# A six-layer transformer kernel: a row buffer for every pair in the routing, statistics in the decay layer, early add-backs in the tile phase

## The edit

In the routing every one of the four pairs has its own normed rows, so ScalarE waits for no scatter. The powers of all eight batches stand ahead of all scatters in GpSimd's program; `choose`, `exponent` and `ranks` of pairs 1 to 3 come after the loop over the batches. In the first routing the zeros that clear the sorted buffer lie where the last pair's rows go later, and seven of the eight pieces of expert weights are worked out on VectorE (four on GpSimd before). Mean and variance for the second routing are taken in the decay layer, behind each batch's addition to x. The add-backs of batches 0 to 3 are issued in the tile block, behind the stores of result tiles 40 and 48, and that block waits for them at its end; those of batches 4 to 7 stay in the layer that follows. The counter name NSLOT is now NTILE.

```diff
-                xn2 = carve(2 * PAIR * ROW).rearrange("p (r t c) -> p r t c", r=2, t=PAIR)
+                xn4 = carve(NPAIRS * PAIR * ROW).rearrange("p (r t c) -> p r t c", r=NPAIRS, t=PAIR)
...
-                mv2 = carve(2 * TPB * 2).rearrange("p (b t n) -> p b t n", b=2, t=TPB)
-                var2, rstd2, shift2 = (carve(2 * TPB).rearrange("p (b t) -> p b t", b=2) for _ in range(3))
+                rstd8, shift8 = (carve(NT).rearrange("p (b t) -> p b t", b=NBATCH) for _ in range(2))
...
-                zeros = carve(8 * ROW) if load else None
+                zeros = xn4[:, NPAIRS - 1, :, :].rearrange("p t c -> p (t c)")
...
-                        for n in range(2):
-                            sp.dma_start(sorted_dram.rearrange("(p n) c -> p n c", p=P)[:, 32 * n:32 * n + 32, :]
-                                         .rearrange("p (k j) c -> p k (j c)", j=8),
-                                         zeros.unsqueeze(1).broadcast_to([P, 4, 8 * ROW])).then_inc(load.cleared, 16)
+                        sp.dma_start(sorted_dram.rearrange("(p k j) c -> p k (j c)", p=P, j=8),
+                                     zeros.unsqueeze(1).broadcast_to([P, NTILE // 8, 8 * ROW])).then_inc(load.cleared, 16)
...
-                        pool.wait_ge(mv_ready, b + 1)
-                        pool.tensor_tensor(rstd2[:, b % 2, :], var2[:, b % 2, :], powers[:, 0:TPB],
+                        if load:
+                            pool.wait_ge(mv_ready, b + 1)
+                        pool.tensor_tensor(rstd8[:, b, :], var_all[:, b, :], powers[:, 0:TPB],
                                            ALU.pow).then_inc(rstd_ready, 1)
...
                         if load and r == 0:
-                            pool.wait_ge(load.cleared, 32)
+                            pool.wait_ge(load.cleared, 16)
...
                     for b in range(NBATCH):
                         rstd_of(b)
...
-                        if load and b >= 6:
+                    for r in range(NPAIRS):
+                        if load and r == NPAIRS - 1:
                             pool.wait_ge(load.wq_ready, 1)
-                            load.expert_weights(pool, 2 * b - 12)
-                            load.expert_weights(pool, 2 * b - 11)
-                        if b == 4 or b == 6:
-                            scatter(b // 2 - 2)
-                    scatter(2)
-                    scatter(3)
-                    pool.wait_ge(scattered[0], 256 * 1)
-                    pool.wait_ge(scattered[1], 256 * 1)
+                            load.expert_weights(pool, 6)
+                        scatter(r)
+                    pool.wait_ge(scattered, 16 * NT)
...
-                        if r >= 2:
-                            dve.wait_ge(scattered[r % 2], 128 * (r // 2))
-                        code = xn2[:, r % 2, :, C]
+                        code = xn4[:, r, :, C]
...
-                    for b in range(1, NBATCH + 3):
-                        if b < NBATCH:
-                            stats_of(b)
-                        if b <= NBATCH:
-                            shift_of(b - 1)
-                        if b % 2 == 1 and b >= 3:
-                            choose((b - 3) // 2)
-                        if b % 2 == 0 and b >= 4:
-                            place((b - 4) // 2)
-                        if load and b == NBATCH:
-                            for n in range(4, 6):
+                    if load:
+                        stats_of(0)
+                        stats_of(1)
+                    for b in range(NBATCH):
+                        shift_of(b)
+                        if load and b + 2 < NBATCH:
+                            stats_of(b + 2)
+                        if b == 4:
+                            choose(0)
+                    for r in range(NPAIRS):
+                        if r > 0:
+                            choose(r)
+                        place(r)
+                        if load:
+                            for n in ((), (0, 1), (2, 3), (4, 5, 7))[r]:
                                 load.expert_weights(dve, n)
-                    if load:
-                        for n in range(6, 8):
-                            load.expert_weights(dve, n)
 
                 @block.scalar
                 def _(act):
                     def normed(b):
                         act.wait_ge(shift_ready, b + 1)
-                        if b >= 4 and b % 2 == 0:
-                            act.wait_ge(scattered[pair_of(b)], 128 * (b // 4))
-                        if b >= 2:
-                            act.wait_ge(xnT_psum, b - 1)
+                        if load and b == NBATCH - 2:
+                            act.wait_ge(load.cleared, 16)
                         for t in range(TPB):
-                            act.activation(xn2[:, pair_of(b), b % 2 * TPB + t, 0:C], x_sb[:, b * TPB + t, :], ACT.Identity,
-                                           bias=shift2[:, b % 2, t:t + 1],
-                                           scale=rstd2[:, b % 2, t:t + 1]).then_inc(xn_ready, 1)
+                            act.activation(xn4[:, b // 2, b % 2 * TPB + t, 0:C], x_sb[:, b * TPB + t, :], ACT.Identity,
+                                           bias=shift8[:, b, t:t + 1],
+                                           scale=rstd8[:, b, t:t + 1]).then_inc(xn_ready, 1)
...
-                    for b in range(NBATCH + 2):
+                    for b in range(NBATCH + 1):
...
-                    for b in range(NBATCH + 2):
+                    for b in range(NBATCH + 1):
                         if b < NBATCH:
                             turn(b)
-                        if 1 <= b <= NBATCH:
+                        if b >= 1:
                             score(b - 1)
                             turn_logits(b - 1)
-                        if b % 2 == 1 and b >= 3:
-                            ranks((b - 3) // 2)
+                        if b == 5:
+                            ranks(0)
+                    for r in range(1, NPAIRS):
+                        ranks(r)
...
+                    for r in range(2):
+                        last_slot = pool.to_reg((40 + 8 * r) * P - 1)
+                        for n in range(4):
+                            pool.wait_ge(y_stored[n], 16 * (5 + r))
+                        for b in (2 * r, 2 * r + 1):
+                            add_back(pool, b, last_slot, added, 40 + 8 * r)
+                    pool.wait_ge(added, 16 * 4 * TPB)
+
+        def add_back(pool, b, last_slot, done, tiles=NTILE):
 
             for t in range(b * TPB, (b + 1) * TPB):
-                pool.indirect_dma_start(x_sb[:, t, :], None, result_dram,
+                pool.indirect_dma_start(x_sb[:, t, :], None, result_dram[0:tiles * P, :],
                                         bass.IndirectOffsetOnAxis(ap=slot_of[:, t:t + 1], axis=0),
                                         bounds_check=last_slot, oob_is_err=True, compute_op=ALU.add).then_inc(done, 16)
...
-                    last_slot = pool.to_reg(NSLOT * P - 1)
-                    add_back(pool, 0, last_slot, added[0])
-                    add_back(pool, 1, last_slot, added[1])
+                    last_slot = pool.to_reg(NTILE * P - 1)
                     norm_rstd(pool, 0, mv_ready, rstd_ready)
 
                     def body(b, i, n):
                         if n is not None:
-                            if n + 1 < NBATCH:
+                            if 4 <= n + 1 < NBATCH:
                                 add_back(pool, n + 1, last_slot, added[n + 1])
                             norm_rstd(pool, n, mv_ready, rstd_ready)
                         if b is not None:
@@ -861,13 +856,13 @@
...
-                    dve.wait_ge(added[0], 16 * TPB)
                     norm_stats(dve, 0, mv_ready, rstd_ready)
                     norm_apply(dve, 0, rstd_ready, xn_ready)
...
                     def body(b, i, n):
                         if n is not None:
-                            dve.wait_ge(added[n], 16 * TPB)
+                            if n >= 4:
+                                dve.wait_ge(added[n], 16 * TPB)
                             norm_stats(dve, n, mv_ready, rstd_ready)
...
                             xi = x_sb[:, bass.ds(i * TPB, TPB), :].rearrange("p t c -> p (t c)")
                             dve.tensor_tensor(xi, pb[:, 0:2, :].rearrange("p k t -> p (k t)"), xi,
                                               ALU.add).then_inc(x_added, 1)
+                            dve.drain()
+                            for t in range(TPB):
+                                dve.bn_stats(stats[:, t, :], x_sb[:, i * TPB + t, :])
+                            dve.drain()
+                            for t in range(TPB):
+                                dve.bn_aggr(mv_all[:, i, t, :], stats[:, t, :])
+                            dve.drain()
+                            dve.tensor_scalar(var_all[:, i, :], mv_all[:, i, :, 1], EPS, None, ALU.add)
...
```

(85 more changed lines are left out.)

3 lines of the change are left out of this document (removed).

## The computation

```python
# x: 8 batches of 512 tokens, 256 channels, f32
def ffn(x):                       # 32 experts, each token uses one
    logits = einsum('bsd,ed->bse', x, router_w)
    probs = softmax(logits)
    top1_w, top1_idx = max(probs), argmax(probs)
    w_q = clip(round(weight / 0.5), -1, 1) * scale[:, None]
    for e in range(32):           # mask_e: 256 x 256 of 0 and 1
        y = einsum('bsi,oi->bso', x, w_q * expert_masks[e])
        out = where(top1_idx == e, y * top1_w, out)
    return out
x = x + 0.5 * ffn(layernorm(x))
x = x + decay_attention(layernorm(x))   # linear attention, 16 heads, a scan over the tokens
x = x + 0.5 * ffn(layernorm(x))
x = x + 0.5 * causal_attention(layernorm(x))
x = x + full_attention(layernorm(x))
x = x + 0.5 * causal_attention(layernorm(x))
```

## The kernel as it stood

| | |
|---|---|
| median of 3 runs | 2186.62 us |
| profiled execution, its time / its span | 2186.8 us / 2184.9 us |
| first routing, last indirect DMA issued at | 139.92 us |
| decay layer, its first instruction at | 231.39 us |
| second routing, its first instruction at | 436.97 us |
| second tile block, its first fetch at | 560.29 us |
| attention layers, their first instruction at | 645.01 us |
| mean granted TensorE clock | 0.902 |

### One profiled run, no edit

How to read it: one execution, slowest core, us unless ns; L and a number is a source line. 1 busy time by engine, 2 the same in 40 slices (tenths; PEclk the granted TensorE clock), 3 DMA queues, 4 the chain that set the end, 5 groups by cost and what they waited for, 6 DMA issues and landing times.

```text
span 2184.9 us, 33991 instructions
## 1 busy us (share of the span) xinstructions
PE 1759.5 (81%) x13352; PEld 879.2 (40%) x13352; DVE 1244.1 (57%) x2038; ACT 835.1 (38%) x842; POOL 763.0 (35%) x792
## 2 busy tenths in 40 slices
PE   2329499832674688999987999999999999999986
PEld 1128255411562344455543333333233355555432
DVE  3344467543233655666675777777666566666630
ACT  2203122132221143444442555555455554444442
POOL 3560454123115244544442312222122144444433
PEclk9959799955797789999997999999899999999985
DMA  9327321001567446656653443344324456666611
GB/s 383 115 84 232 64 29 20 0 20 40 164 178 90 66 70 88 90 81 87 83 80 51 77 67 54 62 67 69 60 50 70 61 83 87 104 95 92 98 42 40
DMA packets 154077, 185.21 MB, mean 85 GB/s; under 512 B 22784, under 2 KB 124608, under 8 KB 151872
## 3 DMA queue, kind: packets, MB, share of 16 engines
q1 hardware_dynamic: 141632, 166.13, 40.4%
q0 software_dynamic: 12288, 16.92, 4.3%
HBM read 67.05 MB, written 38.86 MB: 48 GB/s over the span
## 4 chain that ended last, share of the span: by engine, by line
PE 52%; DVE 6%; POOL 3%; issue 3%; DMA 2%; DVEq 1%; ACT 1%; SPq 1%; POOLq 0%
PE pb L1086 13%; PE pb L1126 12%; PE pb L1103 8%; PE pb L1141 7%; PE pb L1151 5%; PE pb L1145 4%; DVE wdec L1258 4%; PE pb L1109 2%; DMA work<-recips 2%; POOL x_sb L674 2%; DVEq L126 1%; PE pb L1073 1%; ACT work L1234 1%; POOL work L1373 1%; SPq L1391 1%
## 5 line engine op out<-in xcount | busy, mean ns | idle before, releaser
L1258 DVE TENSOR_REDUCE wdec<-pb 128x2 f32<-128x1024 f32 (+2 forms) x640 | 635.4, 1010 | 356.6 <-PE pb L1109 184.6
L1234 ACT ACTIVATE work<-pb 128x2048 f32<-128x2048 f32 x320 | 546.0, 1706 | 461.9 <-PE pb L1086 461.9
L1086 PE MATMUL pb<-arena 17*128 17x512 f32 (+3 forms) x3072 | 355.5, 549 | 9.6 <-ACT work L1234 6.7
L1126 PE MATMUL pb<-work 128*32 128x512 f32 (+3 forms) x3072 | 329.5, 518 | 10.5 <-POOL work L1373 10.2
L1103 PE MATMUL pb<-arena 64*128 64x512 bf16 (+3 forms) x1536 | 254.0, 340 | 96.3 <-DVE wdec L1258 79.9
L1373 POOL TENSOR_SCALAR_AFFINE_SELECT work<-work 128x512 f32<-128x512 f32 x256 | 163.1, 655 | 318.1 <-ACT work L1234 318.0
L1362 POOL TENSOR_TENSOR work<-work 128x512 bf16<-128x512 f32 x96 | 114.6, 1200 | 405.8 <-DVE work L1269 405.8
L1103 PEld LDWEIGHTS pb<-arena 64*128 64x128 bf16 x1536 | 74.7, 94 | 386.0 <-DVE wdec L1258 254.0
L1086 PEld LDWEIGHTS pb<-arena 17*128 17x128 f32 x3072 | 132.3, 192 | 139.2 <-ACT work L1234 64.1
L474 PE MATMUL pb<-ident,work 128*128 128x128 f32 x128 | 33.3, 439 | 135.5 <-ACT work L435 135.3
L1341 POOL TENSOR_TENSOR work<-work 128x512 f32<-128x512 f32 x48 | 62.2, 1295 | 229.2 <-DMA work<-recips 229.2
(11 more groups left out here) (180 smaller groups left out, 2213.3 us busy)
## 6 DMA issues: line engine op xcount, KB each, us to landing
arena<-work SPq DMA_DIRECT2D x576, 128.0 KB, 4.7
work<-recips SPq DMA_DIRECT2D x96, 256.0 KB
work<-sorted_dram SPq DMA_DIRECT2D x64, 260.0 KB, 3.0
result_dram<-work SPq DMA_DIRECT2D x64, 256.0 KB, 2.2
sorted_dram<-work SPq DMA_DIRECT2D x2, 4160.0 KB
arena<-in_ffn_masks SPq DMA_DIRECT2D x8, 1024.0 KB, 29.4
x_sb<-in_x_in SPq DMA_DIRECT2D x8, 512.0 KB, 7.8
out_x<-x_sb SPq DMA_DIRECT2D x8, 512.0 KB, 3.5
```

What stands on the lines that cost most here:

```text
L1086: last = pe.matmul(pb[:, h, at:at + T - q0], k4[rows, i % 2, a, c * P:(c + 1) * P], q4[rows, i % 2, a, q0:T], start=True, stop=True)
L1126: last = pe.matmul(pb[32 * h:32 * h + 32, 6, q0:T], v_aug[:, i % 2, c, a % 2, e, :], probs[:, n % 2, h, at:at + T - q0], start=s == 0, sto ...
L1234: act.activation(probs[:, n % 2, :, 0:w], pb[:, 0:G, 0:w], ACT.Exp, scale=HD ** -0.5).then_inc(exp_done, 1)
L1258: last = dve.tensor_reduce(row_cols[:, :, i2, 4 * g + tt], pb[:, 4:6, at:at + w], AX_X, ALU.max)
```

## Expected

The prediction took no engine as full in either routing: scatters hold up the rows, and rows the logits. Its terms, -41 -40 -17 -10 +12 +7, sum to about -89 us, giving 2096 us, range 2076 to 2118.

## Measured

Change in run time: -4.2%.

The changed kernel took 2093.20 us, median of 5 runs (2088.74 to 2110.98), the kernel before 2185.08 us (5 runs, 2177.79 to 2191.69). The ratio is 0.9584, 95% interval 0.9552 to 0.9616: about 91 us less. The profiled execution of the changed kernel is the slowest of its five, 2111.0 us with a span of 2109.0, so single stages are told from the traces and the total from the runs.

What follows compares the result with a forecast made beforehand.

Steps and rivals of the forecast that it cites:

- 40 and 41: Routings: first to end near 100 instead of 140 us, 40 less; second's last scatter near 512 instead of 554, 41 less.
- batch 6: Second routing: ScalarE stood 19.14 us before this batch until scatters and a power ahead of it on GpSimd were through.
- forecast 17: Attention layers: first power 12 us earlier without eight add-backs ahead, and some 5 us from add-backs of batches 2 and 3.
- the 5 forecast for batches 2 and 3: Attention layers: some 5 us less from the add-backs of batches 2 and 3, besides the earlier first power.
- forecast 10: Decay layer: should start 10 us earlier, likewise without add-backs ahead.
- The forecast had 12: Tile blocks: each waits for sixteen add-backs, ending some 6 us past its old end, twice: 12 us more.
- 16 times 1.87: Tile blocks: sixteen add-backs of 1.87 us each that a block must wait for.
- all sixteen wait for tile 48: Tile blocks: all sixteen add-backs of 1.87 us stand behind tile 48, ending each block some 6 us later.
- 7 us more for the decay layer: Decay layer: statistics add about 2.2 us on VectorE per batch, counted as 0.6 us each and 2 at the end.
- forecast -89: Whole kernel: the sum -41 -40 -17 -10 +12 +7, about -89 us.
- The way to a slower kernel: Clearing and masks keep routing's length, gathers stretch both tile blocks by 15 us, VectorE limits decay: 2205 us; slower, chance 0.02.
- about 100: First routing: should end near 100 instead of 140 us, if the masks for the eight weight pieces have landed.

## Afterwards

### Why the prediction was right, and which step of it was off

**The main cause.** Both routings stood still in a ring of waits: rows waited for the scatters of two pairs before, powers stood behind scatters on GpSimd, and the choosing of the next pair stood behind both. With only the routing part of the change the kernel took 2111.24 us against 2184.89, a ratio of 0.9681 (0.9644 to 0.9719), and its two routings were 38.2 and 40.2 us shorter. In the full change they are 37.5 and 43.8 us shorter, 81 of some 91 us. The forecast, reckoned from the sequence of instructions that is left when no engine waits for a scatter, had 40 and 41.

**How the 43.8 us of the second routing divide.** Own row buffers alone brought it from 123.3 to 106.0 us. Powers ahead with two shared buffers brought it only to 116.4, with statistics already out of it, as ScalarE still stood 19.20 and 19.43 us for scatters. Own rows, powers ahead and moved statistics with the old loop order gave 93.7, and the new order 79.5. So the steps in this sequence are 17.3, 12.3 and 14.2 us, and none is half. The powers with the moved statistics bring 6.9 us while the rows are shared and 12.3 once each pair has its own: removing one wait shows the next. The new order without the other parts was not run.

**A wait was misread.** The forecast put the 19.14 us that ScalarE stood at 482.79 before "batch 6" and gave a power as one of its two causes. It was batch 4, the fifth, and its power had started at 459.15, long before. The 19.20 us that stayed when all powers stood ahead show that it was the shared row buffer alone. The sum did not rest on this, as it was made from the sequence that stays when all waits are gone, and that sequence came as forecast: positions of pair 0 as early as before (33.3 us into the routing, 34.2 before), then scatters back to back, the last at 73.5 us.

**Early add-backs: the gain near the forecast, the price mis-sized.** The add-backs of batches 0 to 3, sixteen indirect DMAs, were moved from the layer behind into the tile block. Of the four kernels with early and the four with late add-backs, the mean attention stage is 1523.1 against 1537.9 us, 14.8 less, with a scatter of 14 us within each four (forecast 17). The start of the stage shows it more clearly: the tenth of ScalarE's activations of 2048 elements there begins 157.7 to 163.3 us into the stage with early add-backs and 173.5 to 175.4 with late ones, 15.0 less in the mean. 12 of these are the first power, 6.7 instead of 18.5 us into the stage; the other 3 us stand against the 5 forecast for batches 2 and 3. The decay layer with its statistics out of it is 194.8 against 205.4 us in the mean, 10.6 less (forecast 10).

Against this stand the tile blocks: 93.4 against 85.6 and 93.6 against 85.0, 16.4 us more. The forecast had 12, as it let each block end some 6 us past its old end; it was 7.8 and 8.6. The sixteen add-backs set that end. In the second tile block of the changed kernel they are issued without a pause from 60.0 to 89.6 us after the first fetch, and the next block begins 4.5 us later, at 94.1. In all eight tile blocks with early add-backs the issue begins 56.9 to 60.1 us in, takes 29.6 or 29.7 us (the forecast's 16 times 1.87 is 29.9), and 4.5 to 5.9 us pass between its end and the next block. The forecast says nothing of this last piece, in which the last add-back lands and the barrier is passed. It also had all sixteen wait for tile 48, where the first eight need only tile 40 and the others followed without a wait.

The add-backs slowed the tile loop as well: its last 24 results took 30.5 to 32.4 us against 26.8 to 28.5 with late ones, at a DMA share of 0.99 in one window where it was 0.69. That did not set the length: in the changed kernel's second block the last result came 86.6 us in, 5.1 us later than before, and with the old 3.2 us behind it the block would have been through at 89.8, short of 94.1. The terms of the early add-backs together say 9 us less (-14.8 -10.6 +16.4); with the early add-backs as the only change the kernel took 2175.09 us, ratio 0.9982 (0.9950 to 1.0014): a gain too small to be certain.

**Statistics in the decay layer: by the stages a small loss.** The forecast had 7 us more for the decay layer; the decay layers with them took 200.7 and 200.9 us with early add-backs, against 194.0 and 195.6, and 210.9 against 205.4 with late ones: 5.5 to 6.0 us. The second routing gains 2.8 us from it (79.5 against 82.3). The total does not show the difference: with the statistics back in the routing the kernel took 2095.23 us, timed apart from the changed kernel's 2093.20. What makes the powers able to stand ahead is not where the statistics are taken but that each batch has its own mean and variance: with the statistics in the routing the powers were ahead too.

**The sum.** By stages: -37.5 -43.8 -14.8 -10.6 +16.4 +5.8, about -85 us (forecast -89); by the runs about -91, with an interval of 84 to 98. That the runs lie nearer to the forecast than the stages do is within their scatter. The forecast of 2096 us is also 2 us under what its own sum gives from 2186.62, 2098.

The profiled pair alone, 2186.8 and 2111.0 us, would say -76: within one and the same code the attention stage moves by 14 us, and the granted clock goes with it. The changed kernel's trace has 1533.4 us there, and three others with the same attention code 1519.0 to 1520.2. For the same 11480 matmuls TensorE was busy 1387.7 us in the first and 1369.6 to 1370.8 us in the three. Between 60 and 100 us into the stage its granted clock was 0.50 and then 0.59 in the changed kernel's trace, the lower of its two levels, 1.2 GHz, for most of 40 us; with the statistics back in the routing it was 0.88 and then 0.54. In the 20 us before that TensorE had been busy 12.0 us in both. Why the clock fell earlier in one of them stays open.

**The way to a slower kernel** that was named, clearing and masks that fill the DMA engines so that the first routing keeps its length, did not come: the clearing held ScalarE for 3.31 us. Nor did its other parts: the tile blocks grew by 7.8 and 8.6 us and not by 15, and VectorE kept 0.82 us of slack in a decay batch.

### What to carry to other kernels

A stage in which no engine is busy can have its length from a ring of waits. Write down who waits for whom in each engine's program order, and reckon the length of the stage from the sequence that is left when all of them are gone. More buffers save only a part (17 of 44 us here) while the instruction that feeds them stands behind slow work in another engine's program.

Work moved into a full stage ends that stage if it lands last. Reckon its end on its own: when it can begin, how long its issue takes, and how long it is from the end of the issue to the next stage (here 60.0, 29.7 and 4.5 us). What it slows beside it costs nothing as long as that ends sooner.

### What the runs showed of the hardware that was not expected

The issue of indirect DMAs takes more than half of the second routing of the changed kernel, 41.1 of 79.5 us: 0.97 us and 0.30 us between two for a scatter of 128 rows, 1.56 and 0.30 us for one that adds, on GpSimd itself. The Trainium skill, "GPSIMD Engine Reference", section "When to use GPSIMD", says that GpSimd's own cores generate the descriptors of such DMAs. That agrees with what is seen here: the 32 scatters took their 41.1 us with no other work on the engine.

A scatter issued beside VectorE's products of expert weights took three times as long. From the timeline of the changed kernel's first routing:

```profile
55.77 4.49 DVE L173 TENSOR_TENSOR arena<-arena,wq 128x2048 f32<-128x2048 f32 x2
55.96 2.95 POOL L271 DMA_INDIRECT sorted_dram<-work,slot_of  x1 [3.60 <-DVEq L394]
59.21 1.90 POOL L271 DMA_INDIRECT sorted_dram<-work,slot_of  x1 [0.30 <-issue]
...
64.04 0.97 POOL L271 DMA_INDIRECT sorted_dram<-work,slot_of  x1 [0.31 <-issue]
```

The issues took 2.95 and 1.90 us instead of 0.97 while VectorE multiplied two operands of 2048 elements from SBUF, and 0.97 again after it. They ended 0.9 us after the first of the two products (58.91, the product near 58.0, halfway through the 4.49 us) and 0.9 us after the second (61.11 and 60.26). The Trainium skill, "SBUF — State Buffer", section "SBUF: two separate sides", says that GpSimd and VectorE share a port pair that one of them locks for a whole instruction, and that a DMA issued from GpSimd cannot have its descriptors written meanwhile. It names VectorE operations in a 2-port mode for this, and those with two SBUF inputs only against a GpSimd operation that reads SBUF. The durations here, beside products with two SBUF inputs, agree with a lock of that kind.

In the kernel before two pairs of scatters met such products (3.02 and 1.82 us at 113.81 and 117.13, 2.95 and 1.90 from 128.09), in the changed kernel three (from 55.96, 70.28 and 89.66). Only the last pair's count, as GpSimd had to wait for positions behind the earlier ones: there the changed kernel has three products and loses 3.8 us (2.98, 1.88 and 1.89 instead of 0.97 each), the kernel before 2.9. With this the first routing's last scatter went out at 102.43, where the forecast had about 100. `choose` and `place`, with operands of at most 256 elements, ran beside scatters in the second routing and the longest issue there took 1.13 us.
